# Gated linear attention on Trainium2: the order of preparation and use in the chunk loop, and of the V projection and the norms

## The edit

The V projection is recorded ahead of the norms of q and k. In the chunk loop, the transposes of chunk cc+2 and the preparation of chunk cc+1 are recorded ahead of the output and update matmuls of chunk cc; the block-diagonal v is read out of its bank before the score matmul writes to that bank; the three VectorE operations are recorded one by one; the output's copy stands ahead of the state update. Since the transposes of chunk cc+2 take the buffer of chunk cc, the update matmuls of the first two chunks of a head pair read k and v of chunk cc+2. A barrier stands ahead of the layer norm, and an operation in the scatter of the experts names the barrier ahead of the experts as a further dependence.

```diff
+                for mc in range(NKC):
+                    sl, pt_, c0 = proj_mm("Wv", mc)
+                    bld.emit("s", lambda e, pt_=pt_, c0=c0, mc=mc: e.copy(
+                        YT[:, A_VF + mc * 256:A_VF + (mc + 1) * 256], pt_[:, c0:c0 + 256]),
+                        reads=[sl], writes=[rvf])
                 sstat = rPB["PS"]
...
-
-                for mc in range(NKC):
-                    sl, pt_, c0 = proj_mm("Wv", mc)
...
+                        rvbd = reg(rSC, g["vbdn"])
+                        bld.emit("v", lambda e, g=g: e.tensor_tensor(
+                            SC[:, g["vbd"]:g["vbd"] + 128], g["scb"][:, 256:384], CN["bdm"][:, :], ALU.mult),
+                            reads=[slc, rCN], writes=[rvbd])
                         bld.emit("t", lambda e, hp=hp, cc=cc, g=g: e.matmul(
                             g["scb"][:, 0:C],
...
                             reads=[rkbd, rqh], writes=[slc])
-                        rvbd = reg(rSC, g["vbdn"])
                         rscm = reg(rSC, g["scmn"])
+                        bld.emit("v", lambda e, g=g: e.tensor_tensor(
+                            SC[:, g["scm"]:g["scm"] + C], g["scb"][:, 0:C],
+                            CN["maskT2"][:, :], ALU.mult),
+                            reads=[slc, rCN], writes=[rscm])
                         rqg = reg(rSC, g["smmn"])
-                        bld.emit("v", [
...
-                        ], reads=[slc, rCN, rqh, rcol], writes=[rvbd, rscm, rqg])
+                        bld.emit("v", lambda e, hp=hp, cc=cc, base=base, g=g: e.tensor_scalar(
+                            SC[:, g["smm"]:g["smm"] + C],
+                            YT[:, A_QH + hp * 256 + cc * C:A_QH + hp * 256 + (cc + 1) * C],
+                            SF[:, base + 20 + cc:base + 21 + cc], None, ALU.mult),
+                            reads=[rqh, rcol], writes=[rqg])
...
                     for cc in range(NC_T):
+                        if cc + 2 < NC_T:
+                            trs[cc + 2] = gla_tr(cc + 2)
+                        if cc + 1 < NC_T:
+                            pregs[cc + 1] = gla_prep(cc + 1, trs[cc + 1])
                         g = GP[cc % 2]
...
+                        bld.emit("s", lambda e, hp=hp, cc=cc, g=g, poc0=poc0: e.copy(
+                            YT[:, A_O + hp * 256 + cc * C:A_O + hp * 256 + (cc + 1) * C],
+                            g["pob"][:, poc0:poc0 + C]),
+                            reads=[slo], writes=[ro])
                         rput = reg(rSF, "PUT")
...
-                        if cc + 2 < NC_T:
-                            trs[cc + 2] = gla_tr(cc + 2)
-                        if cc + 1 < NC_T:
-                            pregs[cc + 1] = gla_prep(cc + 1, trs[cc + 1])
-                        bld.emit("s", lambda e, hp=hp, cc=cc, g=g, poc0=poc0: e.copy(
...
-            pb = list(dbg_toks)
+            pb = bld.barrier(extra=dbg_toks)
             for lam in range(NLN):
...
-                        reads=[rpt, rCN], writes=[rP_])
+                        reads=[rpt, rCN], writes=[rP_], extra=pc_)
```

More of the change, by code:

```diff
@@ L416, in build_nc @@
                         reads=[rmx], writes=[rrb])
-                for mc in range(NKC):
-                    sl, pt_, c0 = proj_mm("Wv", mc)
-                    bld.emit("s", lambda e, pt_=pt_, c0=c0, mc=mc: e.copy(
-                        YT[:, A_VF + mc * 256:A_VF + (mc + 1) * 256], pt_[:, c0:c0 + 256]),
-                        reads=[sl], writes=[rvf])
                 gcols = []
@@ L636, in build_nc @@
                             reads=[rput, rcol, rST], writes=[rST])
-                        if cc + 2 < NC_T:
-                            trs[cc + 2] = gla_tr(cc + 2)
-                        if cc + 1 < NC_T:
-                            pregs[cc + 1] = gla_prep(cc + 1, trs[cc + 1])
-                        bld.emit("s", lambda e, hp=hp, cc=cc, g=g, poc0=poc0: e.copy(
-                            YT[:, A_O + hp * 256 + cc * C:A_O + hp * 256 + (cc + 1) * C],
-                            g["pob"][:, poc0:poc0 + C]),
-                            reads=[slo], writes=[ro])
                 dbg("o", YT[:, A_O:A_O + 2048], [ro.wtok], regs=[ro])
```

## The computation

```python
q = _l2norm((h @ Wq).reshape(B, T, N_HEADS, D_K))
k = _l2norm((h @ Wk).reshape(B, T, N_HEADS, D_K))
v = (h @ Wv).reshape(B, T, N_HEADS, D_V)
alpha = jax.nn.sigmoid(h @ Wg).reshape(B, T, N_HEADS, D_K)

def step(S, inp):
    a_t, k_t, v_t, q_t = inp
    S = a_t[..., None] * S + k_t[..., None] * v_t[..., None, :]
    o_t = jnp.einsum('bhkv,bhk->bhv', S, q_t)
    return (S, o_t)
...
_, o = jax.lax.scan(step, S0, xs)
return o @ Wo
```

## The kernel as it stood

| | us |
|---|---|
| time, median of 2 runs (6971.25 to 6974.6) | 6972.92 |
| the profiled execution's own time | 6989.1 |
| its span on the slowest core | 6987.5 |
| TensorE matmuls busy | 3664.7 |
| VectorE busy | 2578.7 |
| ScalarE busy | 1255.3 |
| GpSimd busy | 549.0 |

### Profiler output for the unedited kernel

One profiled execution on the slowest core, in us unless ns is written; L12 is line 12 of the kernel. 1 busy time (PEld: TensorE's weight loads), 2 busy tenths in 40 slices (PEclk: granted clock), 3 DMA queues, 4 the chain that ended last, 5 costly groups with the idle time before them and its releaser, 6 DMA issues.

```text
span 6987.5 us, 80257 instructions; the slowest of 8 cores (6916.0 to 6987.5 us)
## 1 busy us (share of the span) xinstructions
PE 3664.7 (52%) x23312; PEld 2245.0 (32%) x23312; DVE 2578.7 (37%) x7910; ACT 1255.3 (18%) x4201; POOL 549.0 (8%) x1020
## 2 busy tenths in 40 slices
PE   3554456555355445655535544565544555366553
PEld 1332245322233224532223322453222233255321
DVE  2334412344433441234543344123454333411445
ACT  2222210110222221011022222111102222111110
POOL 2000110000100010000010001000002000100000
PEclk8665679755666558875566655897556666589655
DMA  4000060143400005014340001501334000240223
GB/s 72 4 1 1 7 103 1 20 67 65 88 4 1 1 12 97 1 24 70 61 85 4 1 1 21 88 1 32 65 66 76 4 1 1 39 71 1 49 49 72
DMA packets 113407, 248.92 MB, mean 36 GB/s; under 512 B 11824, under 2 KB 11856, under 8 KB 112992
## 3 DMA queue, kind: packets, MB, share of 16 engines
q0 software_dynamic: 89952, 193.46, 16.8%
q1 hardware_dynamic: 23040, 50.34, 3.4%
HBM read 386.63 MB, written 16.78 MB: 58 GB/s over the span
## 4 chain that ended last, share of the span: by engine, by line
PE 39%; DVE 22%; DMA 14%; issue 13%; ACT 8%; POOL 2%; DVEq 1%; another core or an unknown queue 1%; SPq 1%; ACTq 0%; POOLq 0%
DMA SCb<-WA 5%; DMA WA<-f 4%; PE PA L375 3%; PE PB L375 3%; DMA WA<-w 2%; DVE STATE L630 2%; DVE SCb L587 2%; PE PDB L964 2%; PE PC L940 2%; PE PA L940 2%; DVE SFf L625 2%; PE PA L730 1%; PE PG L964 1%; PE PC L759 1%; PE PA L651 1%
## 5 line engine op out<-in xcount | busy, mean ns | idle before, releaser
L375 PE MATMUL PB<-YT,WA 128*128 128x256 bf16 x2048 | 333.2, 317 | 287.7 <-DVE SFf L453 223.8
L375 PE MATMUL PA<-YT,WA 128*128 128x256 bf16 x2048 | 344.1, 325 | 255.1 <-DVE SFf L453 104.8
L375 PEld LDWEIGHTS PB<-YT,WA 128*128 128x128 bf16 x2048 | 217.8, 112 | 387.7 <-issue 338.2
L375 PEld LDWEIGHTS PA<-YT,WA 128*128 128x128 bf16 x2048 | 218.1, 113 | 361.8 <-issue 311.8
L630 DVE SCALAR_TENSOR_TENSOR STATE<-STATE,SFf 64x64 bf16<-64x64 bf16 x1024 | 296.4, 289 | 63.5 <-DVE SFf L625 3.1
L749 DVE TENSOR_TENSOR YT<-YT,PDB 128x256 bf16<-128x256 bf16 x96 | 40.4, 421 | 706.0 <-PE PDB L744 706.0
L971 DVE CAST WA<-PDB 64x512 bf16<-64x512 f32 x256 | 174.9, 683 | 333.0 <-PE PDB L964 330.8
L442 POOL TENSOR_TENSOR YT<-YT,SCb 128x256 bf16<-128x256 bf16 x256 | 165.5, 667 | 1586.6 <-ACT SCb L517 1159.8
L261 POOL DMA_DIRECT2D WA<-f x128 | 68.4, 581 | 2431.9 <-DVE SCb L895 1413.9
L608 PE MATMUL PA<-SCb 128*128 128x64 bf16 x256 | 54.2, 212 | 319.4 <-DVE SCb L593 319.4
L964 PE MATMUL PDB<-WA,SCb 64*64 64x512 bf16 x256 | 160.8, 628 | 111.7 <-DMA WA<-f 102.6
(11 more groups left out here) (237 smaller groups left out, 8148.9 us busy)
## 6 DMA issues: line engine op xcount, KB each, us to landing
WA<-w POOLq DMA_DIRECT2D x64, 684.0 KB, 37.5
WA<-f POOLq DMA_DIRECT2D x128, 256.0 KB, 9.6
WA<-f POOLq DMA_DIRECT2D x16, 2048.0 KB, 24.2
SCb<-WA SPq DMA_DIRECT2D x256, 128.0 KB
WA<-w POOLq DMA_DIRECT2D x84, 256.0 KB, 55.3
XS<-x POOLq DMA_DIRECT2D x32, 512.0 KB, 10.4
y<-SFf SPq DMA_DIRECT2D x32, 512.0 KB
WA<-Wq POOLq DMA_DIRECT2D x32, 256.0 KB, 11.4
```

Source lines behind the costliest of these rows:

```text
L375: bld.emit("t", [lambda e, kc=kc, mc=mc, wn=wn, pt_=pt_, c0=c0: e.matmul(pt_[:, c0:c0 + 256], wsl(wn, kc, mc * 128, 128), YT[:, A_H + kc * ...
```

## Timing with the edit

Change in run time: -0.95%.

The changed kernel takes 6920.71 us (median of 11 runs, 6901.04 to 6943.39) beside 6980.32 us for the kernel before (median of 10, 6971.25 to 7030.55). The medians differ by 60 us. The ratio over the runs is 0.9905 with a 95% interval of 0.9885 to 0.9925, that is 52 to 80 us less: under 2%, but clear of no change. The profiled execution is the slowest of the eleven (6943.39 us, span 6941.8 us on core 1).

What follows compares the result with a forecast made beforehand. TensorE and VectorE hand work back and forth, neither full; 128 head pairs, about 1,340 us, all lie on the path. Gains of 51 us in the loop and 32 us at the V projection gave 6,890 us, between 6,810 and 6,985.

Steps and rivals of the forecast that it cites:

- TensorE need not wait for the operands it uses next: Chunk loop: chunk cc+1 is prepared ahead of chunk cc's matmuls, sparing TensorE the wait for three operands; part of 51 us.
- VectorE's read is a new round trip of about 0.75 us; the new chunk takes about 2.2 us: Chunk loop: VectorE's read between two preparation matmuls sharing a bank adds about 0.75 us; chunk about 2.2 us, formerly 2.35.
- The first chunk of a head pair pays one more preparation, about 0.5 us: Start of each head pair in the chunk loop: one further preparation, costing about 0.5 us.
- 0.4 us times 128, 51 us: Chunk loop: head pair 9.7 us against 9.96 undisturbed, some disturbance perhaps going too; 0.4 us over 128 head pairs, 51 us.
- The V projection gives 2 us times 16, 32 us: V projection following dense matmuls: about three slow groups saved, one or two given back at gates; 2 us times 16 tiles.
- The barrier before the layer norm and the extra wait in the scatter: nothing: Layer norm and expert scatter: both added waits name work already over by then, so no change in time.
- each chunk costs 0.2 us more, 7,040 us: Chunk loop: round trip open in every chunk, state chain unshortened, 512 chunks each 0.2 us longer; no separate chance given.

Runs made afterwards that it cites:

- the split in the old order: Kernel before, with only block-diagonal v read out of its bank ahead of the score matmul and three VectorE operations recorded one by one: 7236.45 us, ratio 1.0357.

## Looking back

### Why the prediction was right, and where it was off

The prediction was 6,890 us with a range of 6,810 to 6,985, from two gains: 51 us in the chunk loop and 32 us at the V projection. Measured are 6920.71 against 6980.32 us. The direction and the chief place are right. The size owes something to luck: in the traces the loop gave 62 us and the projections 16.5, so one term was 11 us too small and the other, twice too large, 15.5 us too large, and the two errors nearly cancel.

**The main cause of the measured time.** Preparing chunk cc+1 before chunk cc is used takes TensorE's wait for the prepared operands out of the loop. With that order alone (transposes and preparation both moved ahead) the kernel took 6740.58 us, 3.6% less than before, and the loop 1095.9 us instead of 1336.8. The same change also had VectorE read the block-diagonal v out of a PSUM bank before TensorE may write the scores into it, and that gave most of the gain back: with the read moved behind the score matmul and nothing else altered, the changed kernel took 6728.87 us, 192 us less, its loop again 1095.9 us. So the loop's 62 us are 241 us earned by the order and 179 us lost to the read's place. The V projection moved ahead of the norms adds 16.5 us.

**"TensorE need not wait for the operands it uses next."** Right. Before, the output matmul waited 568 us in all for VectorE's last operand; after, only the last of each four chunks waits at that point, for the state update, 186 us.

**"VectorE's read is a new round trip of about 0.75 us; the new chunk takes about 2.2 us."** Right: 2.13 and 2.18 us for the first two steps, and 0.44 us from the start of the read to the score matmul plus about 0.3 back. The prediction put this price only into its sum. It was the larger part of the story: the round trip adds 0.3 to 0.4 us to each of the first two steps (2.13 and 2.18 us against 1.74 and 1.85 with the read behind), nothing to the third, in which nothing is prepared, and 0.69 us to the step between head pairs, where two preparations lie in the open. These are 1.41 us, and times 128 head pairs about 180 us.

**"The first chunk of a head pair pays one more preparation, about 0.5 us."** Too small and wrongly put down: the step grew by 0.74 us, from 2.91 to 3.65, but with the order alone it is 2.96. So with the read behind the score matmul the further preparation adds 0.05 us; the other 0.69 us come with the two round trips.

**"0.4 us times 128, 51 us."** The head pair went from 10.27 to 9.81 us, 0.46 us, and the loop gave 61.9 us over all cores. The 9.7 us worked out for the new one met 9.81; for the old one 9.96 us was the sum without disturbance and 10.27 the fact. Of the gain of 0.4 us, 0.14 us were a guess that some disturbance would go; by the measured head pairs that part is 0.20 us.

**"The V projection gives 2 us times 16, 32 us."** This is the step that missed. The mechanism is there: after the dense K projection TensorE runs V at a granted clock of 1.00 instead of 0.50 (2.4 and 1.2 GHz), and the slow groups, 1.89 and 1.86 us for eight matmuls, move to the gate projection. Three tiles in four gain, 1.6 to 2.1 us each, about the 2 us forecast. But in the first tile of each piece TensorE now reaches the V weights before their transfer is done (8.4 us of waits in four places on the slowest core), and the prediction had no term for that. Where the wait was long, 3.11 us in one such tile, the groups behind it ran at a granted clock of 0.50 again, 1.81 and 1.86 us each; this befell 13 of 32 first tiles, which took 49.9 us against 45.2 in the others. In the mean a first tile gets 1.4 us longer. The sum is 16.5 us. Moved alone, the V projection gave 16 us in the trace and a ratio of 0.999 (0.9969 to 1.0011), which is no measurable difference in the time of the whole kernel.

**"The barrier before the layer norm and the extra wait in the scatter: nothing."** Borne out by the traces as far as they go: everything outside projections, gates and loop took 4105.2 us against 4103.8. They were not run by themselves, so that each of them costs nothing is not shown.

**The rival, "each chunk costs 0.2 us more, 7,040 us".** It needed the old order. With the split in the old order the kernel took 7236.45 us: there the new wait stands ahead of the old one. In the new order the old one is gone, and the chunk is shorter even with the round trip in it.

Why does the read stand ahead of the score matmul or behind it, and not beside it? Both products lie in one bank, in different columns, and the kernel tracks the bank as a whole. The Trainium skill, PSUM — Partial Sum Buffer, section "PSUM bank collisions raise a hardware error", says that two engines may not touch one bank and the same group of 32 partitions at once, even at different addresses. No run here shows it, as all kept the wait; what the wait costs is measured by the runs alone.

The hand-over itself fits what the Trainium skill, Perfetto Trace Analysis, section "Per-instruction lifecycle: what the profiler-reported window actually captures", says: the spread of a semaphore update lies outside the shown duration. In this case's trace VectorE's read ends at 2136.32 us and the matmul that waited for it starts at 2136.47, 0.15 us that no row counts as busy; over all 512 such pairs on core 1 it is 0.144 to 0.146 us.

In the changed kernel the transposes of chunk cc+2 take the buffers of chunk cc ahead of its update matmuls, so that two of four update matmuls of a head pair use another chunk's k and v. That is also so where the order was run alone. So these kernels do not compute the recurrence of the reference in those updates. With the preparation ahead and the transposes left behind, where every update uses its own, the kernel took 6802.92 us, 118 us less than the changed kernel, and its loop 1161.5 us: 175 of the order's 241 us are to be had with the right k and v. The other 66 us came together with the overwritten buffers. No run gave the early transposes buffers of their own, so whether these 66 us can be had with the right k and v is open.

### What to carry to other kernels

In a loop in which two engines pass work back and forth, record the next step's preparation ahead of this step's use; here it was worth 175 us of a loop of 1337 with each chunk's own operands. Moving the transposes ahead as well brought 66 us more, but overwrote operands that were still to be read: count the buffers before a producer is moved. Then look at each operation that sits between two products in the same bank: if it is recorded between them, each engine waits for the other once per step; here one such read, 0.29 us long, cost 179 us until it was recorded behind the second product. And when work is moved earlier, ask whether its weights are there in the first tile, not only in the steady ones, and what the pause does to the clock of the work behind it.

### What the runs showed of the hardware

The operation that scales q on VectorE takes 0.23 us in most chunks, but up to 0.38 us where GpSimd's copy for the next head pair runs at the same time: on core 1 of the changed kernel 0.36 us in the mean of 109 that overlap a copy, 0.23 us in the mean of the other 403. On its timeline:

```profile
2136.93 0.23 DVE L592 TENSOR_SCALAR SCb<-YT,SFf 128x64 bf16<-128x64 bf16 x1
...
2139.01 0.83 POOL L541 COPY SCb<-YT 64x256 bf16<-64x256 bf16 x2 [8.97 <-PE PC L614]
2139.06 0.38 DVE L592 TENSOR_SCALAR SCb<-YT,SFf 128x64 bf16<-128x64 bf16 x1
```

Its busy sum was 132.2 us in the changed kernel and 118.8 with the order alone, where it is the state update that is met instead (295.9 us against 287.8). In the kernel before it is the state update too (118.4 and 296.4 us). When the copy comes decides which operation pays; the sums differ by 5 us, so this is a side matter here.

TensorE had a granted clock of 0.50 (1.2 GHz) through the loop both before and after (first and second row; stretch, us, busy time and count of TensorE matmuls, weight loads, VectorE, ScalarE and GpSimd, granted clock, transfer share, GB/s), and in the loops of the five other kernels too (four tiles of core 1 in each), so none of the loop's gain is the clock's.

```profile
2107.00:2190.00 83.00, 38.13 (x251) 20.55 (x251) 44.71 (x186) 17.77 (x95) 8.25 (x20) 0.50 0.00 1
2090.00:2168.00 78.00, 34.15 (x247) 19.16 (x247) 47.01 (x186) 19.09 (x94) 8.19 (x19) 0.50 0.00 1
```
